# Routing on raw logits, one-hots times token number on ScalarE, and the first expert slot split first

### What does this kernel compute?

```python
x = x + gnn(layernorm(x), edge_index, ...)      # attention over the edges, then batch norm and residual
# experts, on xt = layernorm(x), 6250 x 256
logits = xt @ Wr + br                            # 6250 x 8
probs = softmax(logits)
top_p, top_idx = top_k(probs, 2)
weights = top_p / top_p.sum(-1)
xn = (xt - mean) / sqrt(var + 1e-5)
xe = xn * ln_g[e] + ln_b[e]
y[e] = gelu(xe @ W1[e] + b1[e]) @ W2[e] + b2[e]  # 256 -> 1024 -> 256
x = x + sum over the two chosen e of weights[e] * y[e]
```

### Which lines change?

The softmax goes: the two largest are sought in the logits themselves, and the weights come from one exponential of their difference, on 49 columns instead of 392. The first two steps of the routing move up between the steps of the statistics. ScalarE scales the first two groups of rows before that exponential.
The one-hots get a ring of three buffers instead of two. The product of the tile one-hots and the token number leaves VectorE; ScalarE makes it in 7 activations per round, into tiles whose columns lie side by side, and does so behind its rows and the issues of the metadata stores.
TensorE turns the first slot's rows before it waits for the expert numbers, and VectorE makes the first slot's remainder before it fills the columns of scales and biases and before it looks at any slot's gates.

```diff
@@ -140,9 +140,11 @@
         gate = ffn.take("gate", [P, XR, 3])
         cols = ffn.take("cols", [P, CR, COLS])
         hot = Region(small.at)
-        lane_hot = hot.take("lane_hot", [P, 2, P, 7], F16)
-        tile_hot = hot.take("tile_hot", [P, 2, FT, 7], F16)
-        assert hot.at <= small.at + 7 * ROW * 4
+        HOTS = 3
+        lane_hot = hot.take("lane_hot", [P, HOTS, P, 7], F16)
+        tile_hot = hot.take("tile_hot", [P, HOTS, FT, 7], F16)
+        tile_tok = hot.take("tile_tok", [P, HOTS, 7, FT], F16)
+        assert hot.at <= small.at + 2 * 7 * ROW * 4
         assert ffn.at <= region_acc.at
         region_w1 = Region(region_acc.at)
         w1_hi = region_w1.take("w1_hi", [P, KD, NE, HID], F16)
...
@@ -1513,7 +1515,13 @@
                 if n == 6 * NG:
                     gains(0)
             variances(1)
+            pr = prob[:, :, :]
+            e.wait_ge(logits_kept, NT)
+            vector_order.of(e.tensor_tensor(pr, pr, logits[:, :, :], ALU.add))
             second(1)
+            e.wait_ge(vector_order.sem, vector_order.n)
+            vector_order.of(e.tensor_tensor(pr, pr, rs1[:, :].rearrange("p (n a) -> p n a", a=1).broadcast_to([P, NT, NE]),
+                                            ALU.mult))
             gains(1)
 
         def vector_route(e):
@@ -1533,20 +1541,13 @@
             pr, IE = prob[:, :, :], iota_e[:, :, :]
             peak, at, w0, w1 = (top[:, i, :] for i in range(4))
             by_tile = "p n e -> p e n"
-            e.wait_ge(logits_kept, NT)
             e.wait_ge(vector_order.sem, vector_order.n)
-            tt(pr, pr, logits[:, :, :], ALU.add)
-            tt(pr, pr, per_tile(rs1[:, :]), ALU.mult)
             tt(pr, pr, per_expert(br_row[:, :]), ALU.add)
-            reduce_e(peak, pr, ALU.max)
-            e.tensor_tensor(pr, pr, per_tile(peak), ALU.subtract).then_inc(logits_shifted, 1)
-            e.wait_ge(exps_made, 1)
-            reduce_e(peak, pr, ALU.add)
-            chain(e, e.reciprocal(peak, peak))
-            tt(pr, pr, per_tile(peak), ALU.mult)
             for c, best in enumerate((w0, w1)):
                 F3 = first[:, c, :, :]
                 reduce_e(best, pr, ALU.max)
+                if c:
+                    e.tensor_tensor(peak, w1, w0, ALU.subtract).then_inc(logits_shifted, 1)
                 tt(Q, pr, per_tile(best), ALU.is_equal)
                 tt(Q, Q, IE, ALU.mult)
                 reduce_e(at, Q, ALU.min)
@@ -1555,14 +1556,15 @@
                         meta[:, :, FIRST_COL - D:FIRST_COL - D + 1].rearrange("p n a -> p (n a)"), at, float(NE), ALU.add))
                 tt(F3, IE, per_tile(at), ALU.is_equal)
                 if c == 0:
-                    chain(e, e.scalar_tensor_tensor(pr, F3, -2.0, pr, ALU.mult, ALU.add))
+                    chain(e, e.scalar_tensor_tensor(pr, F3, FAR_BELOW, pr, ALU.mult, ALU.add))
             tt(chosen[:, :, :], first[:, 0, :, :], first[:, 1, :, :], ALU.add)
             e.tensor_tensor(chosen[:, :, :], chosen[:, :, :], per_tile(valid[:, :]), ALU.mult).then_inc(chosen_made, 1)
 
-            tt(peak, w0, w1, ALU.add)
-            chain(e, e.reciprocal(peak, peak))
-            vector_order.of(e.tensor_tensor(meta[:, :, 0:1].rearrange("p n a -> p (n a)"), w0, peak, ALU.mult))
-            e.tensor_tensor(meta[:, :, 1:2].rearrange("p n a -> p (n a)"), w1, peak, ALU.mult).then_inc(meta_made, 1)
+            e.wait_ge(exps_made, 1)
+            chain(e, e.tensor_single_scalar(w0, peak, 1.0, ALU.add))
+            chain(e, e.reciprocal(w1, w0))
+            vector_order.of(e.tensor_copy(meta[:, :, 0:1].rearrange("p n a -> p (n a)"), w1))
+            e.tensor_tensor(meta[:, :, 1:2].rearrange("p n a -> p (n a)"), peak, w1, ALU.mult).then_inc(meta_made, 1)
 
             def by_expert(psum):
                 return bank[psum][:, 0:NT * NE].rearrange("p (e n) -> p n e", n=NT)
@@ -1615,18 +1617,16 @@
             def for_hot(of, n):
                 return of.rearrange("p (a n) -> p a n", a=1).broadcast_to([P, n, NG])
 
-            e.wait_ge(rows_stored[0], 16)
+            for i in range(2):
+                e.wait_ge(rows_stored[i], 16)
             for i in range(TOP * GROUPS):
                 g, c = divmod(i, TOP)
-                if i >= 2:
-                    e.wait_ge(hots_used, i - 1)
-                vector_order.of(e.tensor_tensor(tile_hot[:, i % 2, :, :], iota_tile[:, :, :],
-                                                for_hot(spot16[:, 1, c, tiles(g)], FT), ALU.is_equal))
-                vector_order.of(e.tensor_tensor(lane_hot[:, i % 2, :, :], iota_lane[:, :, :],
-                                                for_hot(spot16[:, 0, c, tiles(g)], P), ALU.is_equal))
-                e.wait_ge(vector_order.sem, vector_order.n)
-                e.tensor_tensor(tile_hot[:, i % 2, :, :], tile_hot[:, i % 2, :, :], for_hot(tok16[:, tiles(g)], FT),
-                                ALU.mult).then_inc(hots_made, 1)
+                if i >= HOTS:
+                    e.wait_ge(hots_used, i - HOTS + 1)
+                e.tensor_tensor(tile_hot[:, i % HOTS, :, :], iota_tile[:, :, :],
+                                for_hot(spot16[:, 1, c, tiles(g)], FT), ALU.is_equal).then_inc(tile_hots_made, 1)
+                e.tensor_tensor(lane_hot[:, i % HOTS, :, :], iota_lane[:, :, :],
+                                for_hot(spot16[:, 0, c, tiles(g)], P), ALU.is_equal).then_inc(hots_made, 1)
 
             def blocks(ap):
                 return ap.rearrange("p (b t) -> p b t", t=FT)
@@ -1660,7 +1660,6 @@
             tt(slot_e[:, 0, :], slot_e[:, 0, :], slot_e[:, 1, :], ALU.add)
             chain(e, e.tensor_single_scalar(expert_of_slot_f[:, :], slot_e[:, 0, :], float(LAST_E), ALU.min))
             e.tensor_copy(expert_of_slot[:, :], expert_of_slot_f[:, :]).then_inc(experts_known, 1)
-            vector_columns(e)
 
         def tensor_stage3(e):
             e.wait_ge(chunk_kept, KD * CHUNKS)
@@ -1685,8 +1684,9 @@
             for i in range(TOP * GROUPS):
                 b, at = divmod(i, 2 * TOP)
                 e.wait_ge(hots_made, i + 1)
+                e.wait_ge(tokens_set, i + 1)
                 for j in range(NG):
-                    made = e.matmul(bank[LIST][:, b * FT:(b + 1) * FT], lane_hot[:, i % 2, :, j], tile_hot[:, i % 2, :, j],
+                    made = e.matmul(bank[LIST][:, b * FT:(b + 1) * FT], lane_hot[:, i % HOTS, :, j], tile_tok[:, i % HOTS, j, :],
                                     start=(at == 0 and j == 0),
                                     stop=(j == NG - 1 and (at == 2 * TOP - 1 or i == TOP * GROUPS - 1)))
                 made.then_inc(hots_used, 1)
@@ -1723,14 +1723,25 @@
             keep_logits(5)
             keep_logits(6)
             sds(1)
+            for g in range(2):
+                rows(g)
             e.wait_ge(logits_shifted, 1)
-            e.activation(prob[:, :, :], prob[:, :, :], ACT.Exp).then_inc(exps_made, 1)
-            for g in range(GROUPS):
+            e.activation(top[:, 0, :], top[:, 0, :], ACT.Exp).then_inc(exps_made, 1)
+            for g in range(2, GROUPS):
                 rows(g)
             e.wait_ge(meta_made, 1)
             e.dma_start(x_rows[0:(NT - 1) * P, D:XROW].rearrange("(n p) c -> p n c", p=P), meta[:, 0:NT - 1, :]
                         ).then_inc(meta_stored, 16)
             e.dma_start(x_rows[(NT - 1) * P:N, D:XROW], meta[0:LAST, NT - 1, :]).then_inc(meta_stored, 16)
+            for i in range(TOP * GROUPS):
+                e.wait_ge(tile_hots_made, i + 1)
+                if i >= HOTS:
+                    e.wait_ge(hots_used, i - HOTS + 1)
+                for j in range(NG):
+                    n = i // TOP * NG + j
+                    made = e.activation(tile_tok[:, i % HOTS, j, :], tile_hot[:, i % HOTS, :, j], ACT.Copy,
+                                        scale=tok_no[:, n:n + 1])
+                made.then_inc(tokens_set, 1)
             e.wait_ge(experts_known, 1)
             e.dma_start(b2_all[:, :, :].rearrange("p e d -> p (e d)"),
                         b2.rearrange("e d -> (e d)").rearrange("(a n) -> a n", a=1).broadcast_to([P, NE * D])
@@ -1778,7 +1789,7 @@
                 load_w2(ee)
             for g in range(GROUPS):
                 e.wait_ge(rows_made, g + 1)
-                store(x_rows, acc, g, rows_stored[min(g, 1)])
+                store(x_rows, acc, g, rows_stored[min(g, 2)])
             for ee in range(EARLY_W2, NE):
                 load_w2(ee)
@@ -1883,11 +1894,13 @@
 
             e.wait_ge(vector_order.sem, vector_order.n)
             e.wait_ge(experts_known, 1)
-            for i in range(2):
-                e.wait_ge(rows_stored[i], (STORED[0], ROWS_STORED)[i])
+            for i in range(3):
+                e.wait_ge(rows_stored[i], ROWS_STORED[i])
+            split_input(0)
+            vector_columns(e)
+            e.wait_ge(vector_order.sem, vector_order.n)
             for s in range(2):
                 columns(s)
-            split_input(0)
```

(16 more changed lines are left out.)

### What does the profiler show before the change?

How to read it: one execution, slowest core, us unless ns; L and a number is a source line. 1 busy time by engine, 2 the same in 40 slices (tenths; PEclk the granted TensorE clock), 3 DMA queues, 4 the chain that set the end, 5 groups by cost and what they waited for, 6 DMA issues and landing times.

```text
span 2221.6 us, 32804 instructions
## 1 busy us (share of the span) xinstructions
PE 1559.6 (70%) x9092; PEld 1214.8 (55%) x9092; DVE 1441.3 (65%) x3115; ACT 1080.1 (49%) x2380; POOL 1218.0 (55%) x1150
## 2 busy tenths in 40 slices
PE   7556656556566665666657656657379999999997
PEld 5434434334344443544434434446269999999996
DVE  7756657656666766576566666687966666666664
ACT  5645554545454545455455455536434444444443
POOL 2366666656566656666566566620036666665653
PEclk9857667767666667767676677677589999999999
DMA  5543444435344434354444343424923333333322
GB/s 172 153 126 96 122 120 106 127 102 143 90 119 130 126 100 133 112 139 106 117 133 128 92 136 100 114 81 141 287 69 49 49 51 50 51 52 49 50 44 35
DMA packets 142668, 233.31 MB, mean 105 GB/s; under 512 B 31128, under 2 KB 107554, under 8 KB 141314
## 3 DMA queue, kind: packets, MB, share of 16 engines
q0 software_dynamic: 62800, 147.54, 28.1%
q1 hardware_dynamic: 69765, 81.13, 11.8%
q10 hardware_dynamic: 9932, 2.52, 0.8%
HBM read 188.81 MB, written 43.15 MB: 104 GB/s over the span
## 4 chain that ended last, share of the span: by engine, by line
PE 45%; DVE 21%; issue 16%; another core or an unknown queue 7%; DMA 4%; ACT 3%; DVEq 2%; SPq 1%; ACTq 0%; POOL 0%; POOLq 0%
PE bank L1175 13%; PE bank L1930 13%; PE bank L1947 12%; DVE acc L1078 8%; DVE gather_ring L1105 4%; PE bank L929 2%; PE bank L1154 2%; DMA x_rows<-meta 1%; DVEq L1078 1%; DMA w_stage<-in_L_ffn_W 1%; PE bank L678 1%; PE bank L1911 1%; DVE w_out L1004 1%; SPq L877 1%
## 5 line engine op out<-in xcount | busy, mean ns | idle before, releaser
L1060 POOL DMA_INDIRECT gather_ring<-node_table,src_slot x879 | 843.4, 959 | 513.5 <-issue 265.6
L1175 PE MATMUL bank<-gather_ring,onehot 128*128 128x264 f32 x1758 | 708.0, 562 | 517.4 <-issue 275.7
L1175 PEld LDWEIGHTS bank<-gather_ring,onehot 128*128 128x128 f32 x1758 | 457.7, 278 | 711.4 <-issue 337.4
L1078 DVE TENSOR_TENSOR acc<-acc,bank 128x264 f32 x879 | 377.2, 429 | 358.1 <-remote 137.1
L1213 ACT ACTIVATE bank<-zbuf 128x64 f32<-128x64 f32 x110 | 25.0, 227 | 649.3 <-DVE zbuf L1100 453.4
L2014 POOL DMA_INDIRECT out_rows<-y,token_idx x105 | 203.6, 1939 | 219.2 <-DMA out_rows<-y,token_idx 152.8
L1930 PE MATMUL bank<-xe,w_hi 128*128 128x256 f16 (+1 forms) x1792 | 284.4, 267 | 1.0 <-ACT hid L1982 0.7
L1982 ACT ACTIVATE hid<-bank,cols 128x256 f32<-128x256 f32 (+1 forms) x448 | 210.4, 551 | 141.3 <-PE bank L1930 138.4
L1947 PE MATMUL bank<-w,hid_hi 128*128 x1680 | 278.3, 273 | 0.1
L1196 ACT ACTIVATE onehot<-iota_free,neg_dst 128x128 f32<-128x128 f32 x880 | 267.3, 386 | 0.0
L1105 DVE TENSOR_TENSOR gather_ring<-gather_ring,bank 128x2048 f32<-128x2048 f32 x110 | 250.5, 2277 | 2.0 <-issue 1.7
(11 more groups left out here) (284 smaller groups left out, 1821.3 us busy)
## 6 DMA issues: line engine op xcount, KB each, us to landing
w_stage<-in_L_ffn_W SPq DMA_DIRECT2D x16, 1024.0 KB
dst_row<-dst_rows SPq DMA_DIRECT2D x110, 128.0 KB
gather_ring<-node_table,src_slot POOLq DMA_INDIRECT x879
w_split<-w_out SPq DMA_DIRECT2D x32, 256.0 KB
w<-w_split SPq DMA_DIRECT2D x8, 1024.0 KB, 12.6
node_table<-acc SPq DMA_DIRECT2D x24, 264.0 KB
xt<-in_x SPq DMA_DIRECT2D x24, 256.0 KB
r_ring<-in_x SPq DMA_DIRECT2D x6, 896.0 KB, 11.6
```

The source lines that it names most:

```text
L1060: e.indirect_dma_start(out=gather_ring[:, b % GB, j, :], out_offset=None, in_=node_table, in_offset=bass.IndirectOffsetOnAxis(ap=src_slot[ ...
L1078: e.tensor_tensor(a, a, bank[AGG[s % len(AGG)]][:, 0:ROW].rearrange("p (a c) -> p a c", a=1), ALU.add).then_inc(added, 1)
L1175: e.matmul(bank[AGG[s % len(AGG)]][:, 0:ROW], onehot[:, b % OHB, j, :], gather_ring[:, b % GB, j, :], start=True, stop=True).then_inc(summ ...
```

### How fast was the old version?

| what | value |
|---|---|
| time, median of 3 | 2214.05 us (2206.78 to 2220.02) |
| profiled execution: its own time, span | 2223.44 us, 2221.6 us |
| PE, DVE, ACT, POOL busy in the span | 70%, 65%, 49%, 55% |
| mean granted TensorE clock | 0.777 |
| largest entries of the chain that ended last | PE L1175 13%, L1930 13%, L1947 12%; DVE L1078 8% |

### What happened to the run time?

Run time went up by 1.4%.

The changed kernel takes 2248.29 us (median of 9, 2239.39 to 2252.41) against 2214.59 us (median of 10). The ratio (of the means) is 1.0144, 95% interval 1.0123 to 1.0166, so it is slower by about 1.4%, and the time lies 5 us above the upper end of the forecast range.

What follows compares the result with a forecast made beforehand. The second metadata store's issue was expected to decide, holding ScalarE's copies: last product near 1638 instead of 1613.2 us, +25, less 3.4 for the first slot, about +22, 2236 us. Predicted 2235 us, range 2211 to 2243.

Steps and rivals of the forecast that it cites:

- the length of the copies on ScalarE: 98 one-hot copies estimated at 0.28 us each, 27 us in all, putting the last product near 1638 us, before at 1613.2.
- the new order of the first slot: VectorE's fp16 remainder, made at 1628.23 though ScalarE's part was done at 1624.83, made at once gives back 3.4 us.
- its likeliest case: Copies behind the second metadata store's issue cannot start until ScalarE's queue is free; slower by over 0.5%: chance 0.64.
- When the queue comes free: ScalarE's queue, held 28.38 us from 1585.05 before, comes free near 1611 as row scaling ends some 2.5 us sooner.
- The rival named in the prediction: Issue holds back no copies or is short: they start near 1588, end near 1615; about 2213 us; no own chance given.
- the shorter routing: VectorE's routing before the token list shortens by about 4.3 us, first maximum near 1563.8 instead of 1568.16; no term in sum.

### Why was the prediction right in its main cause and wrong in its size?

The forecast was 2235 us and at most 2243; the kernel took 2248.29 us, 33.7 us more than before. Two terms of the forecast failed: the length of the copies on ScalarE, set 7.2 us too small, which is more than the 5.3 us by which the time left the range, and the new order of the first slot, which was to give back 3.4 us and gave 0.2.

**What the loss is.** The change moved the product of one-hots and token numbers from VectorE to ScalarE, behind two metadata stores that ScalarE issues. The issue of the second of them occupied ScalarE's queue for 31.44 us; ScalarE stood idle for 26.03 us of it, and then needed 34.17 us for 98 copies, with the token list, and so the experts, waiting for them. With only the order of the two stores swapped the ratio to the kernel before fell from 1.0144 to 1.0025, about 26 us, the two issues took 0.49 and 0.43 us, and by the traces the first expert product came 25.6 us sooner. With the product back on VectorE and all the rest of the change kept it was 0.9987 (0.9956 to 1.0019), no difference from before that the runs resolve. The prediction had this as its likeliest case: the copies start when the queue comes free, not when the rows end. That step held.

**When the queue comes free: 2 us off in this execution.** I put it near 1611 us, 2.5 us earlier than before, because the stores are issued earlier. Counted from the end of the edge stage that is 124.1 us; it came free at 126.3, against 126.5 before. The store was issued earlier, and the issue of the one behind it took longer, 31.44 us instead of 28.38. But 126.3 is the latest of four traces with this order of the stores: with the product back on VectorE the queue came free at 123.1 us, with the one-hots laid out the other way at 124.2, with the first slot's old order at 125.0. So the forecast lies within what one execution differs from another, and these 2 us may be chance.

The Trainium skill, in "DMA: Bandwidth & Descriptors", section "Issuing engines are not separate DMA queues", says that the sequencer's time to initiate a DMA "is usually small relative to the DMA itself". The trace agrees for the large metadata store, in issue for 0.38 us, and shows an exception: 31.44 us for the small one behind it.

**The length of the copies: 7.2 us off, the term that was mis-sized most.** I took 0.28 us each, from an activation of 128 neighbouring fp32 columns (0.304 us), so 27 us for 98. They took 0.349 us each, 34.17 us, from the start of one to the start of the next. The copy reads every seventh fp16 value. With the one-hots laid out so that it reads neighbours, a copy took 0.278 us, the estimate. The number was right for the shape and wrong for the access pattern, which the diff shows. That layout did not make the kernel faster (ratio 1.0225), as VectorE's write of the same values, now strided, took 3.41 us instead of 0.60.

The Trainium skill, in "SBUF — State Buffer", section "Door 1: The DMA port swizzle", says that SBUF is read in lines of 16 bytes and that at least two accesses per line are needed for full speed. A step of seven fp16 values is 14 bytes, so most accesses come to a new line, and by that sentence the read should be slower; 0.349 against 0.278 us agrees. The same note counts a stride of up to 8 bf16 values, also 2 bytes each, as free; the step of seven here was not free, and the measurement decides.

**The first slot: 3.4 us expected back, 0.2 us received.** I reasoned that VectorE made the first slot's remainder late, because it waited for the second slot's rows, and that doing it at once would start the experts sooner. This step failed. TensorE turns the second slot's rows ahead of the first slot's product in its own program order, and they land last. From first gather to first expert product it was 10.24 us before, 10.40 after, and 10.63 with only the first slot's old order restored. What it follows is those rows: with the new order kept and the product back on VectorE, TensorE began to turn them 7.2 us after the first gather instead of 9.5, and the first product came after 8.3 us. The remainder that I leaned on ends only 0.1 us after TensorE's turning of the second slot's rows, so it was one of two waits that end together.

**What made up for a part.** Before, the first gather was issued 1.3 us after the list was complete, since it waited for the metadata; after, 0.3 us. The tail from the last product to the list is 0.5 us shorter too.

**The sum.** Forecast to the first expert product: 1638 - 1613.2 - 3.4 = +21.4 us. Add 2.2 for the queue, 7.2 for the copies, 3.6 for the first slot, take off 1.0 for the metadata wait and 0.5 for the tail: 32.9, as the traces show from the edge stage's end (142.0 to 174.9 us). The measured medians differ by 33.7 us.

The two profiled spans differ by 30.6 us: 32.9, less the 4.5 us by which the edge stage happened to be shorter, plus 2.2 us behind the first expert product (594.9 us against 592.6). Of these 2.2 us, 1.55 are one wait of TensorE for gathered rows near the end, which the kernel before does not have. The forecast had no term for it. The longer stretch was there with the stores swapped and with the other layout too (594.8 and 594.9 us), and not with the product on VectorE or the first slot's old order (592.7 and 592.9); its cause stays open.

**Routing.** The forecast gave the shorter routing no gain of its own. In the changed kernel it has none, as the copies wait for ScalarE's queue. With the product on VectorE again the list was complete 4 us before the gather, which waited for the metadata: of 6.0 us by which the list came earlier than before, 3.4 reached the first gather, as the metadata stores were issued earlier too. That trace came to the first expert product 5.3 us sooner than the one before, which the times (ratio 0.9987) do not resolve.

The rival named in the prediction, that the issue holds nothing back, would have needed the copies to start near 1583 on the changed kernel's clock. They do so only with the stores swapped. Even then the kernel is not faster than before (ratio 1.0025, interval 1.0002 to 1.0048): the list is complete 8.3 us later than before, where that rival had 2.

### What carries over to other kernels?

Before work is put on an engine, look at the issues of DMAs that stand ahead of it in its program: an issue that holds up nothing on an engine with no work left becomes dead time for what is placed behind it. A small store behind one of some 6000 pieces was the one that stood here, so issue the small one first. The swap together with the product left on VectorE was not run; there the first gather waits 4 us for the metadata. Price a moved operation by its stride as well as by its shape, and before an order is changed on one engine, look for the second wait that ends at the same place on another.

### What did the runs show of the hardware?

- The second of two stores on ScalarE's queue was in issue for 28.38 to 31.44 us (five traces) behind a store of 6144 pieces of 16 bytes, while the large one itself was issued in 0.38 us. In the other order both took under 0.5 us. What exactly the second one waits for (room for its pieces, or the first store's progress) was not separated, nor how far the expert weights that load at the same time stretch it.
- Instructions behind the standing issue did not start, while ten row activations ahead of it in the program went on running for 5 us.
- A ScalarE copy of 105 fp16 values took 0.278 us with neighbouring reads and 0.349 us with reads 14 bytes apart, from the start of one to the start of the next; a single record lasts 0.44 to 0.50 us in the second case.
- A VectorE comparison of 735 fp16 values took 0.60 us with neighbouring writes and 3.41 us with writes 210 bytes apart, in groups of seven.
- TensorE's seven products of a round, 128x105 fp16, took 0.80 us with the moving tile contiguous and 1.36 us with its values seven apart, both at a granted clock of 0.50 and with the weights seven apart.
